# An adaLN block with attention and a dense top-2 expert layer: four reorderings of the preparations, the weight loads and the last expert

### What is the reference?

```python
x = resid                                   # (16, 512, 128) float32
mod = (silu(c) @ wmod).reshape(16, 6, 1, 128)
sa, ca, ga, sb, cb, gb = ...                # ga, gb: magnitude at least 0.25
h = layernorm(x) * (1 + ca) + sa
x = x + ga * attention(h)                   # causal, 16 heads of 64
h = layernorm(x) * (1 + cb) + sb
logits = h @ Wr + br                        # 8 experts, top 2, softmax over the kept
y = einsum('etd,te->td', gelu(h @ W1[e] + b1[e]) @ W2[e] + b2[e], weights)
x = x + gb * y                              # all 8 experts are computed for all tokens
```

### What was edited?

It has four parts. (1) The preparations: W_Q and W_K are loaded in two slices, the first of 128 columns; six dummy products stand ahead of the modulation products, which are handed over in parts; the first two modulation columns are evacuated before the layernorm is applied; each tile is transposed as it comes; q and k of pair 0 begin with the products that need only h_hi; the split of W_V moves behind the masks of pair 0, W_out's into pair 1, and q and k of pair 1 are evacuated earlier. (2) W2 of experts 2 to 5 is loaded ahead of the routing rows of batch 0. (3) In batch 0, h_hi of batch 1 is rounded two operations earlier. (4) The last expert's second layer is computed in two halves of 256 columns, each followed by its weighting and gating.

```diff
 @block.sync
-for dst, src, load in zip(raw_w, (W_Q, W_K, W_V), load_w):
-    sp.dma_start(dst, src.rearrange("d h c -> d (h c)")).then_inc(load, 16)
+for i, src in enumerate((W_Q, W_K)):
+    sp.dma_start(raw_w[i][:, 0:P], src.rearrange("d h c -> d (h c)")[:, 0:P]).then_inc(load_first[i], 16)
 sp.dma_start(b1_rows, ...); sp.dma_start(b2_rows, b2)
+for i, src in enumerate((W_Q, W_K)):
+    sp.dma_start(raw_w[i][:, P:QK], src.rearrange("d h c -> d (h c)")[:, P:QK]).then_inc(load_w[i], 16)
+sp.dma_start(raw_w[2], W_V.rearrange("d h c -> d (h c)")).then_inc(load_w[2], 16)
...
-load_second(0)
-load_second(1)
+for e in range(6):
+    load_second(e)
 lay_weights(0, True)
-for e in range(2, E):
+for e in range(6, E):
     load_second(e)
 @block.tensor
+keep_busy(6)
 pe.wait_ge(silu_ok, 1)
 pe.wait_ge(load_mod, 16)
-for j in range(6):
-    mm = pe.matmul(s_banks[0][:, j * B:(j + 1) * B], wmod_sb[:, j * D:(j + 1) * D], silu_c, ...)
-mm.then_inc(mod_ps, 1)
-h_transposes(0)
-keep_busy(5)
+modulation(s_banks[0], (0, 1))
+modulation(s_banks[1], (2, 3))
+for t in range(NT):
+    pe.wait_ge(ln_xn, t + 1)
+    mm = pe.transpose(s_banks[3][:, t * P:(t + 1) * P], xn[:, t, :], ident[:, :])
+mm.then_inc(lnT_ps, 1)
+modulation(s_banks[1], (4, 5))
+keep_busy(4)
+pe.wait_ge(h_rounded, 1)
 pe.wait_ge(first_split, 1)
-project_q(0, 0)
+pe.matmul(q_bank, wq[0][:, 0:P], h_hi[:, :], start=True, stop=False)
+pe.matmul(q_bank, wq[1][:, 0:P], h_hi[:, :], start=False, stop=False)
 pe.wait_ge(first_split, 2)
-project_k(0, 0)
+pe.matmul(k_bank, wk[0][:, 0:P], h_hi[:, :], start=True, stop=False)
+pe.matmul(k_bank, wk[1][:, 0:P], h_hi[:, :], start=False, stop=False)
+pe.wait_ge(h_rest, 1)
+pe.matmul(q_bank, wq[0][:, 0:P], h_lo[:, :], start=False, stop=True).then_inc(qk_ps, 1)
+pe.matmul(k_bank, wk[0][:, 0:P], h_lo[:, :], start=False, stop=True).then_inc(qk_ps, 1)
...
-second_layer(B - 1, E - 1, False)
+pe.wait_ge(y_weighted, expert(B - 1, E - 1) - 1)
+for half in range(2):
+    cols = slice(half * 2 * P, (half + 1) * 2 * P)
+    for c in range(HC):
+        if half == 0:
+            pe.wait_ge(hid_lo_ok, HC * expert(B - 1, E - 1) + c + 1)
+        hi, lo = hid_hi[:, (E - 1) % 2, c, cols], hid_lo[:, (E - 1) % 2, c, cols]
+        pe.matmul(Y_LAST[half], w2_hi[:, E - 1, c, :], hi, start=(c == 0), stop=False)
+        pe.matmul(Y_LAST[half], w2_lo[:, E - 1, c, :], hi, start=False, stop=False)
+        mm = pe.matmul(Y_LAST[half], w2_hi[:, E - 1, c, :], lo, start=False, stop=(c == HC - 1))
+    mm.then_inc(y_ps, 1)
 @block.scalar
 round_first(0)
+round_first(1)
 act.wait_ge(mod_ok, 1)
 h_evac(0)
 round_h(0)
-round_first(1)
 round_weights(0)
-round_weights(1)
 round_q(0, 0, False)
 round_k(0, 0)
+round_weights(1)
 round_weights(2)
-round_weights(3)          # now after the exponentials of pair 0
...
 exponentials(b, p, 0, 0)
-exponentials(b, p, 1, 0)
 if begin:
     round_q(*nxt, False)
     round_k(*nxt)
+exponentials(b, p, 1, 0)
...
+if e == 7 and first:
+    router_round_h(b + 1)
 round_chunk(b, e, 0, young)
 hidden_chunk(b, e, 2, young)
-if e == 7 and not last:
+if e == 7 and not first and not last:
     router_round_h(b + 1)
 @block.vector
 ln_stats(0)
+dve.wait_ge(mod_ps, 1)
+link(dve.tensor_copy(mod_cols[:, 0:2, :]..., s_banks[0][:, 0:2 * B]))
+dve.tensor_scalar(mod_cols[:, 1, :], mod_cols[:, 1, :], 1.0, None, ALU.add).then_inc(mod_ok, 1)
 ln_apply(0)
-dve.wait_ge(mod_ps, 1)
-link(dve.tensor_copy(mod_cols[:, :, :]..., s_banks[0][:, 0:6 * B]))
+split_first(0)
+split_first(1)
+dve.wait_ge(mod_ps, 3)
+link(dve.tensor_copy(mod_cols[:, 2:6, :]..., s_banks[1][:, 2 * B:6 * B]))
 link(dve.tensor_scalar(mod_cols[:, 4, :], mod_cols[:, 4, :], 1.0, None, ALU.add))
-dve.tensor_scalar(mod_cols[:, 1, :], mod_cols[:, 1, :], 1.0, None, ALU.add).then_inc(mod_ok, 1)
-split_first(0)
 rest_h(0)
-split_first(1)
 split_weights(0)
+dve.wait_ge(b_ps, 1)                        # b1, b2 columns: before q and k, not after W_K
+dve.tensor_copy(b1_cols[:, :], ...); dve.tensor_copy(b2_cols[:, :], ...).then_inc(b_ok, 1)
 rest_q(0, 0)
 rest_k(0, 0)
 split_weights(1)
-dve.wait_ge(b_ps, 1)
-dve.tensor_copy(b1_cols[:, :], ...); dve.tensor_copy(b2_cols[:, :], ...).then_inc(b_ok, 1)
-split_weights(2)
...
 mask_and_max(b, p, 0, 1)
+if begin:
+    rest_q(*nxt)
+    rest_k(*nxt)
 mask_and_max(b, p, 1, 1)
...
-if begin:
-    split_weights(3)
+if first and p < 2:
+    split_weights(2 + p)
...
-dve.wait_ge(y_ps, expert(B - 1, E - 1) + 1)
 dve.wait_ge(w_laid[E - 1], 16 * B)
-for half in range(2):                       # both halves weighted, then both gated
-    dve.scalar_tensor_tensor(out=acc[:, cols], in0=y_banks[(E - 1) % 2][:, cols], ...)
 dve.wait_ge(half_gated, 1)
 for half in range(2):
     cols = slice(half * 2 * P, (half + 1) * 2 * P)
+    dve.wait_ge(y_ps, expert(B - 1, E - 1) + half + 1)
+    dve.scalar_tensor_tensor(out=acc[:, cols], in0=Y_LAST[half], ...).then_inc(half_weighed, 1)
     dve.wait_ge(half_weighed, half + 1)
     dve.scalar_tensor_tensor(out=acc_gated[:, cols], in0=acc[:, cols], ...).then_inc(half_gated, 1)
```

More of the change, by code:

```diff
@@ L219, in adaln_moe_kernel @@
             y_banks = [banks[:, 4, :], banks[:, 5, :]]
+            Y_LAST = [banks[:, 5, 0:2 * P], banks[:, 0, 0:2 * P]]
             hT_bank, wT_bank, out_bank = banks[:, 6, :], banks[:, 6, :], banks[:, 6, :]
@@ L265, in adaln_moe_kernel @@
             load_w = [sem(f"load_w_{n}") for n in "qkvo"]
+            load_first = [sem(f"load_first_{n}") for n in "qk"]
             w_rounded = sem("w_rounded")
@@ L739, in _, with modulation @@
                     pe.transpose(g_bank[:, 0:B], c_rows, ident[0:B, 0:B]).then_inc(c_ps, 1)
+                    def modulation(bank, js):
+                        for j in js:
+                            mm = pe.matmul(bank[:, j * B:(j + 1) * B], wmod_sb[:, j * D:(j + 1) * D], silu_c,
+                                           start=True, stop=True)
+                        mm.then_inc(mod_ps, 1)
+                    keep_busy(6)
                     pe.wait_ge(silu_ok, 1)
                     pe.wait_ge(load_mod, 16)
-                    for j in range(6):
-                        mm = pe.matmul(s_banks[0][:, j * B:(j + 1) * B], wmod_sb[:, j * D:(j + 1) * D], silu_c,
-                                       start=True, stop=True)
-                    mm.then_inc(mod_ps, 1)
-                    h_transposes(0)
-                    keep_busy(5)
+                    modulation(s_banks[0], (0, 1))
[7 more added lines that the diff above has]
+                    pe.wait_ge(h_rounded, 1)
                     pe.wait_ge(first_split, 1)
-                    project_q(0, 0)
+                    pe.matmul(q_bank, wq[0][:, 0:P], h_hi[:, :], start=True, stop=False)
+                    pe.matmul(q_bank, wq[1][:, 0:P], h_hi[:, :], start=False, stop=False)
                     pe.wait_ge(first_split, 2)
-                    project_k(0, 0)
+                    pe.matmul(k_bank, wk[0][:, 0:P], h_hi[:, :], start=True, stop=False)
[3 more added lines that the diff above has]
+                    pe.matmul(k_bank, wk[0][:, 0:P], h_lo[:, :], start=False, stop=True).then_inc(qk_ps, 1)
                     pe.wait_ge(load_b, 32)
@@ L895, in round_first @@
                         (hi, lo), raw = flat_w[i], raw_w[i]
-                        act.wait_ge(load_w[i], 16)
+                        act.wait_ge(load_first[i], 16)
                         act.activation(hi[:, 0:P], raw[:, 0:P], ACT.Copy).then_inc(first_rounded, 1)
@@ L1022, in body @@
                             exponentials(b, p, 1, 1, [0])
+                            if begin:
+                                round_weights(3)
                             if p == 6 and not last:
@@ L1216, in _ @@
                     ln_stats(0)
+                    dve.wait_ge(mod_ps, 1)
+                    link(dve.tensor_copy(mod_cols[:, 0:2, :].rearrange("p j b -> p (j b)"), s_banks[0][:, 0:2 * B]))
+                    dve.tensor_scalar(mod_cols[:, 1, :], mod_cols[:, 1, :], 1.0, None, ALU.add).then_inc(mod_ok, 1)
                     ln_apply(0)
-                    dve.wait_ge(mod_ps, 1)
-                    link(dve.tensor_copy(mod_cols[:, :, :].rearrange("p j b -> p (j b)"), s_banks[0][:, 0:6 * B]))
+                    split_first(0)
+                    split_first(1)
+                    dve.wait_ge(mod_ps, 3)
+                    link(dve.tensor_copy(mod_cols[:, 2:6, :].rearrange("p j b -> p (j b)"), s_banks[1][:, 2 * B:6 * B]))
                     link(dve.tensor_scalar(mod_cols[:, 4, :], mod_cols[:, 4, :], 1.0, None, ALU.add))
-                    dve.tensor_scalar(mod_cols[:, 1, :], mod_cols[:, 1, :], 1.0, None, ALU.add).then_inc(mod_ok, 1)
-                    split_first(0)
                     rest_h(0)
-                    split_first(1)
                     split_weights(0)
+                    dve.wait_ge(b_ps, 1)
+                    dve.tensor_copy(b1_cols[:, :], g_bank[:, B:B + E * HC])
```

(19 more changed lines are left out.)

### What did one profiled run look like?

How to read it: one execution, slowest core, us unless ns; L and a number is a source line. 1 busy time by engine, 2 the same in 40 slices (tenths; PEclk the granted TensorE clock), 3 DMA queues, 4 the chain that set the end, 5 groups by cost and what they waited for, 6 DMA issues and landing times.

```text
span 1985.6 us, 46640 instructions
## 1 busy us (share of the span) xinstructions
PE 1968.6 (99%) x12729; PEld 1539.9 (78%) x12729; DVE 1691.6 (85%) x4515; ACT 1586.3 (80%) x3777; POOL 737.4 (37%) x1212
## 2 busy tenths in 40 slices
PE   8999999999999999999999999999999999999999
PEld 6777777777777777777777777778888888888887
DVE  7887887888888888888878878899999998999998
ACT  7888888888888888888888888877777767777775
POOL 3444444444444444444444445122222222222221
PEclk9999999999999999999999999999999999999999
DMA  4100000000000000000000000212111111111111
GB/s 131 49 2 0 0 0 0 0 0 0 0 0 0 0 0 0 0 0 0 0 0 0 0 1 12 75 52 69 60 53 48 48 53 48 48 48 48 48 62 40
DMA packets 42268, 49.46 MB, mean 25 GB/s; under 512 B 3128, under 2 KB 24176, under 8 KB 42224
## 3 DMA queue, kind: packets, MB, share of 16 engines
q1 hardware_dynamic: 41968, 48.41, 7.7%
q0 software_dynamic: 256, 0.53, 0.1%
HBM read 44.47 MB, written 4.46 MB: 25 GB/s over the span
## 4 chain that ended last, share of the span: by engine, by line
PE 97%; ACT 1%; DMA 1%; DVE 1%; issue 0%; SPq 0%; POOL 0%; DVEq 0%; ACTq 0%; POOLq 0%
PE banks L546 15%; PE banks L561 15%; PE banks L520 13%; PE banks L621 6%; PE banks L623 6%; PE banks L642 6%; PE banks L622 6%; PE banks L641 6%; PE banks L640 6%; PE banks L470 4%; PE banks L468 4%; PE banks L469 4%; PE banks L583 1%; PE banks L585 1%; PE banks L584 1%; PE banks L607 1%
## 5 line engine op out<-in xcount | busy, mean ns | idle before, releaser
L446 POOL TENSOR_SCALAR probs<-probs,rdenom 128x512 f32<-128x512 f32 (+3 forms) x1024 | 525.5, 541 | 683.6 <-DVE rdenom L1145 683.6
L860 ACT ACTIVATE probs<-probs,neg_max 128x256 f32<-128x256 f32 (+3 forms) x1024 | 567.6, 555 | 72.3 <-DVE neg_max L1136 70.0
L1136 DVE CUSTOM_DVE_ANT_0 probs<-banks,mask_w 128x256 f32<-128x256 f32 (+3 forms) x1024 | 435.8, 482 | 79.0 <-PE banks L520 77.5
L961 ACT ACTIVATE hidden<-banks,b_cols 128x512 f32<-128x512 f32 x512 | 348.9, 687 | 183.8 <-PE banks L623 181.6
L1311 DVE TENSOR_TENSOR hid_lo<-hidden,hid_hi 128x512 fp32r<-128x512 f32 x512 | 379.3, 752 | 50.4 <-ACT hid_hi L969 36.9
L546 PE MATMUL banks<-ident,probs 128*128 128x128 f32 x2560 | 339.7, 275 | 1.0 <-POOL probs L446 0.7
L1129 DVE COPY probs_T<-banks 128x512 f32<-128x512 f32 x384 | 258.4, 687 | 88.1 <-PE banks L546 87.9
L432 POOL TENSOR_TENSOR acc<-acc,y_w 128x512 f32<-128x512 f32 x110 | 159.1, 1446 | 463.0 <-DVE y_w L1324 456.7
L546 PEld LDWEIGHTS banks<-ident,probs 128*128 128x128 f32 x2560 | 287.2, 140 | 45.7 <-DVE neg_max L1136 19.2
L561 PE MATMUL banks<-probs_T,v_sb 128*64 128x512 f32 (+3 forms) x2048 | 303.9, 439 | 0.0
L561 PEld LDWEIGHTS banks<-probs_T,v_sb 128*64 128x64 f32 x2048 | 135.7, 136 | 146.8 <-issue 119.6
(11 more groups left out here) (152 smaller groups left out, 3374.2 us busy)
## 6 DMA issues: line engine op xcount, KB each, us to landing
w_rows<-w_kept SPq DMA_DIRECT2D x128, 256.0 KB, 3.9
x_all<-in_L_attn_resid_dram SPq DMA_DIRECT2D x16, 256.0 KB, 2.7
w_raw<-in_L_ffn_W_dram SPq DMA_DIRECT2D x16, 256.0 KB, 5.5
out_dram<-y_result SPq DMA_DIRECT2D x15, 256.0 KB, 2.3
v_sb<-in_L_attn_W_Q_dram SPq DMA_DIRECT2D x1, 512.0 KB, 5.1
v_sb<-in_L_attn_W_K_dram SPq DMA_DIRECT2D x1, 512.0 KB, 6.0
v_sb<-in_L_attn_W_V_dram SPq DMA_DIRECT2D x1, 512.0 KB, 7.3
hidden<-in_L_attn_W_out_dram POOLq DMA_DIRECT2D x2, 256.0 KB, 5.8
```

The lines of the kernel that those rows point to most:

```text
L446: pool.tensor_scalar(part, part, rdenom[:, p % 2, 4 * h + r:4 * h + r + 1], 1.0, ALU.mult, ALU.mult)\
L860: act.activation(part, part, ACT.Exp, bias=neg_max[:, p % 2, col:col + 1], scale=-1.0, accum_out=denom[:, p % 2, col:col + 1]).then_inc(p_ ...
L961: act.activation(hidden[:, e % 2, c, :], banks[:, c, :], ACT.Gelu, bias=b1_cols[:, e * HC + c:e * HC + c + 1]).then_inc(hid, 1)
L1136: dve.tensor_tensor_reduce(out=probs[:, p % 2, h, at:at + n], in0=S_BANK[u][h][:, col:col + n], in1=mask_w[:, 512 - n:512], scale=-SCALE, ...
```

### What were the times without the change?

| | before |
|---|---|
| median of 3 runs | 1987.75 us (1987.14 to 1988.05) |
| profiled execution, own time | 1987.38 us |
| its span | 1985.6 us |
| TensorE matmul (PE) busy | 1968.6 us (99%) |
| VectorE (DVE) busy | 1691.6 us (85%) |
| ScalarE (ACT) busy | 1586.3 us (80%) |
| GpSimd (POOL) busy | 737.4 us (37%) |
| chain that ended last: PE's share | 97% |

### Did it help?

New time over old: 0.9978, so close to no change.

| | before | changed |
|---|---|---|
| median of 17 runs each | 1988.08 us | 1983.97 us |
| lowest and highest | 1986.99 to 1989.57 | 1982.76 to 1984.56 |
| ratio, 95% interval | | 0.9978 [0.9971, 0.9984] |
| profiled execution, own time | 1987.38 us | 1984.03 us |
| its span | 1985.6 us | 1982.2 us |

The change is worth 0.22%, about 4.1 us by the medians and 3.4 us by the two spans.

The account below looks back on a forecast made before the run. TensorE was taken to bound the kernel, busy 1968.6 of 1985.6 us. Start 1.7, first experts 2.1 and end 0 sum to 3.8 us gained, so 1984.0 us, range 1982.3 to 1986.2.

Parts of the forecast that it names:

- the experts of the first batch: Experts of batch 0: ScalarE waits 4.34 us for W2 and TensorE with it for w_lo; net gain 2.1 us.
- the first wait: TensorE's first wait for w_lo in batch 0, 0.8 us plus 0.5 of stalls, goes with W2 loaded before the routing rows.
- the passage to batch 1: TensorE's second wait for w_lo, 1.2 us, hangs on a VectorE backlogged from the first wait; 0.8 us gained.
- the start: Preparations and first pairs of batch 0: first scores near 13.9 us; after the later pair and split terms, net gain 1.7 us.
- the stalls behind the named wait: Expert stage of batch 0, behind TensorE's first wait for w_lo: 0.5 us of stalls that go with it.
- the earlier first h: Start: two modulation columns evacuated first and tiles transposed as they come bring the first h 0.7 us earlier.
- beginning q and k at h_hi: Start: beginning q and k at h_hi takes off about 0.6 us more before the first scores.
- the bias columns: Start: moved ahead of W_K's split, which holds the first scores until 15.92, they gain about 0.7 us.
- pair 1: Start of attention: the 2.2 us wait for k of this pair shrinks by about 0.5 us.
- the splits of W_V and W_out: Pairs 0 and 1: 1.22 us each on VectorE, now falling where the softmax needs it; they give back about 0.8 us.
- The end: Last expert: first half ready 1.3 us earlier, but VectorE busy until about 1980.3 gating expert 6, then four dependent operations; net 0.
- The way to slower: Splits hold masks of pairs 0 and 1; late routing rows stop TensorE several us: about 1992 us; chance of slower 0.05.

### Why the prediction came out right, and where its steps missed

The forecast was 3.8 us of gain and 1984.0 us; measured were 4.1 us by the medians and 1983.97 us, with 0.22% where 0.19% was said. A change within 0.2% had been given the larger chance, 0.53 against 0.42 for faster; the measured one, 0.16 to 0.29% by its interval, lies on that border. The main cause of the gain is in the experts of the first batch, where TensorE waited twice for operands that VectorE made late: 2.8 of the 3.4 us between the two spans were taken there (1.70 us at the first wait, 1.13 us at the passage to batch 1). The sum was right because two misses cancelled, which is luck: the experts gave 0.7 us more than forecast, and the start, compared at equal rate of TensorE, 0.6 us less.

**The first wait: cause right, size too small.** The forecast said that ScalarE starved for W2 (4.34 us), that VectorE and then TensorE starved behind it, and that loading W2 of experts 2 to 5 ahead of the routing rows ends this, for 1.3 us. With this order alone the stretch shrank from 18.50 to 16.80 us, by 1.70, the same as in the whole change. The term that was mis-sized is the stalls behind the named wait: 0.5 us was taken for them and they came to about 0.8, beside 0.9 for the wait itself. (In two other executions with the old order the stretch took 18.41 and 18.21 us, so the gain is 1.4 to 1.7 us.) In the kernel before, the next three groups of products each start late. The last two of them start 0.06 us after ScalarE has emptied a bank, at 1264.73 and 1265.83, and it empties one every 1.1 us:

```profile
1263.20 0.47 PE L621 MATMUL banks<-h_hi,w_hi 128*128 128x512 f32 x1 [0.75 <-DVE w_lo L1292]
...
1264.79 0.50 PE L621 MATMUL banks<-h_hi,w_hi 128*128 128x512 f32 x1
...
1265.89 0.50 PE L621 MATMUL banks<-h_hi,w_hi 128*128 128x512 f32 x1
```

Undisturbed groups follow each other by 0.68 us; here it is up to 1.1. The bracket shows the first stall only, the starts show them all.

**The passage to batch 1: one of two causes missed, size too small.** The forecast gave 0.8 of its 1.24 us, because it held VectorE's backlog, a consequence of the late W2, to be what it hung on; it gave the earlier rounding of batch 1's h_hi no price. With W2 early and nothing else changed, VectorE had no backlog, waited 1.18 us for h_hi from ScalarE, and TensorE waited 1.2 us as before. With the rounding early and nothing else changed, VectorE did not wait for h_hi but was still backlogged, and 0.39 us were gained (in one execution). With everything but the early rounding, the 1.2 us were back. Only both together take it to 0.38 us from 1.51. Two causes ended within 0.3 us of each other, and each hid the other: the kernel before shows VectorE waiting only 0.28 us for h_hi, and read alone this bracket makes the earlier rounding look worth no more.

```profile
1292.47 0.69 DVE L1264 TENSOR_TENSOR h_lo<-hf,h_hi 128x512 fp32r<-128x512 f32 x1 [0.28 <-ACT h_hi L934]
```

In the changed kernel nothing holds that operation. It starts 3.2 us earlier, 2.15 us of which TensorE's own work had already been moved forward, so 1.1 us earlier relative to the products that need it:

```profile
1289.23 0.69 DVE L1299 TENSOR_TENSOR h_lo<-hf,h_hi 128x512 fp32r<-128x512 f32 x1
1289.84 0.68 DVE L1327 TENSOR_TENSOR w_lo<-w_raw,w_hi 128x512 fp32r<-128x512 f32 x1
```

What TensorE waits for at the passage is w_lo of the last expert's W2, which VectorE makes right behind h_lo and which the first products of batch 1 do not use. With that wait placed behind those products h_lo would be the bound, which ends 0.6 us before w_lo; this was not run.

Ahead of h_hi on ScalarE stands a pair of table loads around the routing exponential. In the run with W2's order alone they start at 1286.05 and 1288.12, 1.28 us each, and h_hi follows at 1291.66. That they are what makes it late is not shown: no run took them out, the changed kernel has both, and what took off the 1.1 us was to move h_hi ahead of two operations. The Trainium skill, "ScalarE: Activation LUTs", section "What ACT_TABLE_LOAD costs", gives about 1283 ns for a table load; the trace agrees. For the whole of a switch, with a drain, the page gives about 2.66 us; here the next operation starts 1.30 us after the load starts, and the measurement decides.

**The start: direction right, size too large.** The forecast had the first scores 2.0 us earlier: 0.7 by the earlier first h, 0.6 by beginning q and k at h_hi, 0.7 by the bias columns. It added 0.5 at pair 1 and took off 0.8 for the splits of W_V and W_out, net 1.7. The comparison must be made between executions that reach TensorE's full rate at about the same time, which, read from the spacing of the products, varied from about 11.2 to 13.9 us. At equal rate the first scores come at 15.92 against 14.89 (early) and at 16.70, the mean of two, against 15.63 (late): 1.05 us, half of what was forecast. Where it went shows in the rows of q (ScalarE) and k (VectorE), first of the kernel before, then of the changed one:

```profile
12.69 0.60 ACT L841 ACTIVATE q_hi<-banks 128x512 fp32r<-128x512 f32 x1
...
14.00 0.69 DVE L1117 TENSOR_TENSOR k_lo<-banks,k_hi 128x512 fp32r<-128x512 f32 x1
...
15.71 0.16 DVE L1231 COPY b_cols<-banks 128x8 f32<-128x8 f32 x1
```

```profile
12.57 0.60 ACT L872 ACTIVATE q_hi<-banks 128x512 fp32r<-128x512 f32 x1 [1.77 <-PE banks L771]
...
13.80 0.68 DVE L1151 TENSOR_TENSOR k_lo<-banks,k_hi 128x512 fp32r<-128x512 f32 x1
```

The mis-sized term is q and k: they are complete at 14.48 us instead of 14.69, 0.2 us earlier and not 0.7 + 0.6 = 1.3. The first h did come 0.9 us earlier (0.6 without the earlier arrival of wmod in that execution), and their first product started 1.1 us earlier, at 10.63 instead of 11.72. But two of the six products and part of a third still ran at the lower rate, where the kernel before had all six at the full one, and in the new order q is complete only with the fifth product, so that ScalarE got it at 12.57 instead of 12.69. The bias columns gave 0.8 us, about as forecast: between the end of k and the first scores lay 1.2 us, and 0.4 are left. Those 0.4 us are TensorE's own queue, which the forecast left out: in all five profiled executions with the new start the first scores follow without a pause on the eight dummy products ahead of them (12.91 to 14.89 here), and no run made these fewer. The six new dummy products held the modulation products back too, until 5.43 us, where two executions with the old start began them at 5.10 and 5.16; and the four ahead of q and k ended at 10.63, while h_hi was ready at 9.96. With those four taken out, q and k started at 9.77, but at 1.2 GHz, and the first scores came at 14.83, no earlier.

Nothing was added at pair 1, since the pause before its scores stayed at 2.2 us: the masks of pair 0, now behind q and k, end it instead of k. And the moved splits gave back 0.1 us and not 0.8: at full clock it takes 9.38 us from the scores of pair 1 to those of pair 2 in the kernel before, and 9.51 to 9.53 in three executions with the new start. In the kernel before, the split of W_V already stood ahead of pair 0's masks (15.78 to 17.00 us) and that of W_out ahead of pair 1's (21.60 to 22.82). So at equal rate the start is worth about 1.1 us, 0.6 less than forecast.

Whether the change also makes TensorE reach its full rate sooner stays open. Three executions with the old start reached it by about 11.7, 13.6 and 13.9 us, five with the new start at about 11.2, 11.2, 11.7, 12.6 and 13.4; their first W1 products of the experts came at 1241.03 to 1242.58 and at 1239.85 to 1240.58, 1.7 us apart in the mean; a part of that is the low clock described below, which two of the three and two of the five had. The preparations alone measured 1.4 us by medians, with an interval too wide to tell 1.1 from 1.7.

**The two spans hide 0.6 us of it.** They show 0.45 us at the start, because the changed kernel's execution ran at 1.2 GHz from about 22 to a little after 25 us and that of the kernel before did not. The low clock does not need the change: two other executions with the old start had it too. It costs 0.6 us (10.12 to 10.14 us in the four executions that had it, instead of 9.38 to 9.53 in the others, from the scores of pair 1 to those of pair 2). With 1.1 + 1.7 + 1.1 + 0.1 us by stages the sum is 4.0. The medians say 4.1, with an interval from 3.2 to 5.8.

**The end: right.** The forecast gave the column halves nothing, because VectorE would still be busy with expert 6 when the first half is ready, and four dependent operations follow. So it is. The chain of the changed kernel at its end (start, us, what):

```profile
1975.39 0.76 DVE y_w L1359
...
1976.24 0.76 DVE acc_gated L1480
...
1977.09 0.50 DVE acc L1487
...
1977.61 0.48 DVE acc_gated L1491
1978.09 0.41 DVE acc L1487
...
1978.52 0.49 DVE acc_gated L1491
```

The chain is VectorE's from 1973.27 on, 4 us before TensorE's last product starts at 1977.31. From the last product with W1 to the end it takes 10.95 us with halves, and 11.00 without; the runs with the old end took 10.95 to 11.02, those with halves 10.95 to 10.98. TensorE starts the last products of the first half between 1975.5 and 1975.9, and their result waits for VectorE until 1977.09.

**The way to slower** that the prediction named, late routing rows and masks held by the two splits, did not happen: the first weighting of an expert started without a wait at 1258.38 us, and with W2's order alone the stretch lost nothing. Pair 1's first mask stood behind the split of W_V, but it began only 1.19 us after its scores where it had been 0.94, and pair 0's began 0.79 after them where it had been 0.99.

### What carries over to other kernels?

When a wait ends within a few tenths of a microsecond of a second cause, removing either alone shows little (here 0.03 and 0.39 of 1.13 us): look at what the waiting engine would have met next, as here h_lo behind VectorE's backlog, and price the two together. Dummy products ahead of a wait hold TensorE's queue: compare when the last of them ends with when the operand is ready, here 0.4 us apart at the first scores. Size a stall by the spacing of the products behind it, not by the bracket of the first. Before comparing the first 30 us of two profiles, check in both when TensorE reached its full rate and whether its clock fell behind a pause, since this alone moved the start by 0.8 and 0.6 us.

### What did the hardware show that was not expected?

- A pause of TensorE of 2.2 us was followed by 1.2 GHz for about 3 us in four of the six profiled executions that had it open (the changed kernel and those with W2's order alone, the preparations alone and the early rounding alone), and in neither of the two in which seven dummy products filled it. Two filled executions are few; that the filling prevents it is suggested, not shown.
- The same start code gave its first scores at 15.92, 16.74 and 16.67 us. The Trainium skill, "TensorE: Matmul & The Clock Gate", section "Part 1: The HAM clock gate (the "warmup" mystery)", says that the number of slow matmuls at the start differs from run to run of one kernel; the traces agree: of the six products of q and k none, more than five and more than four ran at the lower rate.
- In the first microseconds the granted clock is printed as 1.00 while the products' spacing is that of the lower rate. In the changed kernel 8 matmuls of dummy products hold the queue from 8.93 to 10.63 us, 0.21 us each, and 16 of the same from 12.91 to 14.89, 0.12 us each:

```profile
8.93 2.06 PE L740 MATMUL banks<-mask_w,ident 128*128 128x128 f32 x8
...
12.91 2.05 PE L740 MATMUL banks<-mask_w,ident 128*128 128x128 f32 x16
```

There the rate has to be read from the rows, not from the clock column. So the low clock that is printed between about 9.3 and 12.7 us where the four dummies are taken out, behind a pause of 1.24 us, need not be a fall.
